# Single-row fetches of a gather divided anew between SyncE and ScalarE: 160 + 96 instead of 176 + 80, with 32-register loads on SyncE

**Trace summary.** How to read it: one execution, slowest core, us unless ns; L and a number is a source line. 1 busy time by engine, 2 the same in 40 slices (tenths; PEclk the granted TensorE clock), 3 DMA queues, 4 the chain that set the end, 5 groups by cost and what they waited for, 6 DMA issues and landing times.

```text
span 10260.2 us, 182385 instructions
## 1 busy us (share of the span) xinstructions
PE 7268.9 (71%) x29040; PEld 5568.9 (54%) x29040; DVE 5530.6 (54%) x23827; ACT 4113.2 (40%) x12195; POOL 7537.9 (73%) x7946
## 2 busy tenths in 40 slices
PE   5776767767676676776767677686776767767666
PEld 4555555555555554555555555564555545555455
DVE  4555555555555555555555555555555555555553
ACT  2443434334344343434434334343443434434333
POOL 3777777777777777777777777777777777777776
PEclk7888888889888888888888888888888888888888
DMA  2334333333333333333333433334333333333333
GB/s 78 109 109 115 109 115 109 109 110 109 114 107 113 107 109 112 107 114 105 109 113 108 115 107 109 112 107 115 106 109 112 109 115 106 109 111 109 110 109 93
DMA packets 494019, 1116.18 MB, mean 109 GB/s; under 512 B 180372, under 2 KB 230036, under 8 KB 492437
## 3 DMA queue, kind: packets, MB, share of 16 engines
q0 software_dynamic: 380928, 1040.70, 35.3%
q1 hardware_dynamic: 85012, 52.90, 1.9%
q10 hardware_dynamic: 26880, 10.57, 0.5%
HBM read 1099.19 MB, written 4.19 MB: 108 GB/s over the span
## 4 chain that ended last, share of the span: by engine, by line
SPq 37%; issue 16%; PE 13%; ACTq 12%; ACT 9%; DVE 9%; DMA 3%; DVEq 0%
SPq L290 28%; ACTq L703 10%; SPq L284 9%; ACT diag L677 5%; PE bank L480 4%; PE bank L493 3%; ACTq L697 2%; DMA sp_at<-last_at 1%; PE bank L455 1%; PE bank L496 1%; DMA last_rows<-table 1%; ACT L668 1%; DMA out<-yb 1%; DVE yb L1049 1%; DVE pick L1010 1%
## 5 line engine op out<-in xcount | busy, mean ns | idle before, releaser
L344 POOL DMA_INDIRECT rows<-table,row_i x7936 | 7536.6, 950 | 2677.9 <-issue 2493.1
L480 PE MATMUL bank<-rows,diag 128*128 128x256 f32 x15872 | 4009.0, 416 | 1182.3 <-ACT kv L683 1167.8
L480 PEld LDWEIGHTS bank<-rows,diag 128*128 128x128 f32 x15872 | 3348.4, 213 | 1836.1 <-issue 1187.2
L677 ACT ACTIVATE diag<-ident,wgt 128x128 f32<-128x128 f32 x8192 | 2443.4, 389 | 45.6 <-issue 42.2
L683 ACT ACTIVATE kv<-bank 128x256 f32<-128x256 f32 x512 | 196.7, 384 | 4378.9 <-issue 2942.9
L968 DVE MAX8 half<-bank 128x8 f32<-128x128 f32 x1024 | 253.8, 289 | 1989.6 <-PE bank L465 1966.2
L493 PE MATMUL bank<-kT,qT 128*128 128x128 f32 (+3 forms) x1024 | 540.0, 623 | 184.3 <-DVE kT L1045 184.3
L711 ACT ACTIVATE prob<-bank,nrow 128x128 f32<-128x128 f32 (+3 forms) x512 | 270.1, 528 | 824.3 <-DVE nrow L1033 824.3
L1010 DVE TENSOR_TENSOR pick<-bank,pos 128x864 f32<-128x864 f32 x512 | 541.2, 1057 | 17.6
L1013 DVE TENSOR_TENSOR pick<-pick,bank 128x864 f32<-128x864 f32 x512 | 539.3, 1053 | 17.8
L1016 DVE TENSOR_REDUCE row_f<-pick 128x16 f32<-128x864 f32 x512 | 539.0, 1053 | 17.7
(11 more groups left out here) (134 smaller groups left out, 8527.1 us busy)
## 6 DMA issues: line engine op xcount, KB each, us to landing
last_rows<-table SPq DMA_DIRECT2D x22528, 1.0 KB
last_rows<-table ACTq DMA_DIRECT2D x10240, 1.0 KB
rows<-table,row_i POOLq DMA_INDIRECT x7936
adj_sb<-adjT SPq DMA_DIRECT2D x16, 1024.0 KB, 6.3
xb<-x_in SPq DMA_DIRECT2D x16, 256.0 KB
out<-yb SPq DMA_DIRECT2D x15, 256.0 KB
w_sb<-w SPq DMA_DIRECT2D x2, 1024.0 KB
sp_at<-last_at SPq DMA_DIRECT2D x128, 0.7 KB
```

Source lines behind the costliest of these rows:

```text
L344: pool.indirect_dma_start(rows[:, GROUP * ring + k, :], None, table, bass.IndirectOffsetOnAxis(ap=row_i[:, par, t, GROUP * g + k:GROUP * g ...
L480: last = mm(kv_ps[:, 0:2 * D], diag[:, t % 2, k, :], row, start=(k == 0), stop=(k == TOPK - 1))
L677: last = A(diag[:, t % 2, k, :], ident[:, :], ACT.Copy, scale=wgt[:, par, t, k:k + 1])
```

**Starting point.**

| | us | share of the span |
|---|---|---|
| time, median of 3 | 10256.72 (10249.86 to 10279.91) | |
| profiled execution: time / span | 10262.42 / 10260.2 | |
| GpSimd (POOL) busy | 7537.9 | 73% |
| TensorE (PE) busy | 7268.9 | 71% |
| VectorE (DVE) busy | 5530.6 | 54% |
| ScalarE (ACT) busy | 4113.2 | 40% |
| chain that ended last: SyncE's queue (SPq), lines 290 and 284 | | 28% and 9% |
| chain that ended last: ScalarE's queue (ACTq), lines 703 and 697 | | 10% and 2% |

**Reference program.**

```python
kv_scores, indices = _pk(x, Wq_pk, pk_keys)            # 16 scores and 16 row numbers per token and head
ind = indices + offsets[None, None, :, None]           # offsets: head * 128 * 128
k = jnp.einsum('bnhk,bnhkd->bnhd', kv_scores, keys_table[ind])
v = jnp.einsum('bnhk,bnhkd->bnhd', kv_scores, values_table[ind])
sim = jnp.einsum('bihd,bjhd->bhij', q, k)              # then causal softmax, times v, times Wo
```

**Patch.** SyncE takes 160 rows in 5 loads of 32 registers instead of 176 rows in 11 loads of 16. ScalarE takes 96 rows instead of 80, still in chunks of 16, now two in each of tiles 0, 1 and 2 (before: one, two, two). SyncE's loads of the next batch and its store of the last one stay behind the 32nd and the 64th of its rows.

```diff
-CHUNK = 16
-SP_CHUNKS = 11
-ACT_CHUNKS = SINGLE * P // CHUNK - SP_CHUNKS
-ACT_FIRST = SP_CHUNKS * CHUNK // SINGLE
-ACT_CHUNKS_OF_TILE = [(0,), (1, 2), (3, 4), ()]
+SP_CHUNK, SP_CHUNKS = 32, 5
+ACT_CHUNK, ACT_CHUNKS = 16, 6
+ACT_FIRST = SP_CHUNK * SP_CHUNKS // SINGLE
+ACT_CHUNKS_OF_TILE = [(0, 1), (2, 3), (4, 5), ()]
...
             def last_chunk(par, c):
                 _, at = nc.values_load_multi_w_load_instructions(
-                    sp_at[0:1, par, c * CHUNK:(c + 1) * CHUNK], engines=(mybir.EngineType.SP,),
+                    sp_at[0:1, par, c * SP_CHUNK:(c + 1) * SP_CHUNK], engines=(mybir.EngineType.SP,),
...
-                for r in range(CHUNK):
-                    p, k = divmod(c * CHUNK + r, SINGLE)
+                for r in range(SP_CHUNK):
+                    p, k = divmod(c * SP_CHUNK + r, SINGLE)
                     sp.dma_start(last_rows_bytes[p:p + 1, par, k, :],
...
-                        if (h, c) == (0, 1):
+                        if (h, c) == (0, 0):
                             if not last:
                                 load_adj(b + 1)
...
-                        if (h, c) == (0, 3) and not last:
+                        if (h, c) == (0, 1) and not last:
                             load_x(b + 1)
...
-                    act_at[0:1, par, c * CHUNK:(c + 1) * CHUNK], engines=(mybir.EngineType.Activation,),
+                    act_at[0:1, par, c * ACT_CHUNK:(c + 1) * ACT_CHUNK], engines=(mybir.EngineType.Activation,),
...
-                for r in range(CHUNK):
-                    p, k = divmod(SP_CHUNKS * CHUNK + c * CHUNK + r, SINGLE)
+                for r in range(ACT_CHUNK):
+                    p, k = divmod(SP_CHUNKS * SP_CHUNK + c * ACT_CHUNK + r, SINGLE)
                     act.dma_start(last_rows_bytes[p:p + 1, par, k, :],
```

More of the change, by code:

```diff
@@ L127, in program @@
         last_at = sb("last_at", [P, 2, SINGLE], U32)
-        sp_at = sb("sp_at", [1, 2, SP_CHUNKS * CHUNK], U32)
-        act_at = sb("act_at", [1, 2, ACT_CHUNKS * CHUNK], U32)
+        sp_at = sb("sp_at", [1, 2, SP_CHUNKS * SP_CHUNK], U32)
+        act_at = sb("act_at", [1, 2, ACT_CHUNKS * ACT_CHUNK], U32)
         diag = sb("diag", [P, 2, TOPK, P])
```

**Predicted.** The prediction took a serial loop per head, ScalarE's fetches, its copy, then TensorE's next tile, as the bound. From 10257 us it added 750 for the chunk and took off 354 and 15: about 10640 us, between 10450 and 10760.

**After the run.** Slower: a run takes 4.1% more time than it did.

The changed kernel takes 10666.6 us (median of 4, 10646.26 to 10690.55) against 10258.5 us (median of 4): slower by 4.1% (ratio 1.0408, 95% interval 1.0387 to 1.0428).

The account below looks back on a forecast made before the run.

Parts of the forecast that it names:

- The sum: Whole kernel: 10257 + 750 - 354 - 15 = about 10640 us; slower was given 0.84.
- The loop: ScalarE and TensorE, per head: TensorE combines tile t+1 only after ScalarE's copy of tile t, issued behind its row fetches.
- The price of a chunk: ScalarE, tile 0: 16 added fetches with their load cost about 6.4 us a head, 819 us over 128 heads.
- The discount: Tile 0: 750 us taken instead of 819, as some copies wait for TensorE or VectorE anyway.
- Nothing later in the head takes that back: Rest of the head: none of the added 6.4 us returns, since tiles 1 and 2 end on ScalarE too.
- The 354 us: SyncE's part, 70.75 us a head, shrinks at least 6.4 us, returning at most TensorE's single-row wait, 354.2 us.
- The 15 us behind the last head: End of the run: SyncE's shorter part returns some 15 us more behind the last head.
- no longer the limit once the loop is slower: GpSimd, 7536.6 us busy and 2493.1 us between issues, hardly waits and stops being the limit with the slower loop.
- The way to the other side: Rival: SyncE's 70.75 us sets the head's period, ScalarE's chunk hides, GpSimd becomes the floor, about 10150 us; faster given 0.11.

**Why the change is slower, and where the prediction was right and wrong.**

**The main cause.** The kernel became 4.1% slower because ScalarE got a second chunk of 16 row fetches in tile 0 of every head, ahead of the copy that TensorE's next tile waits for. With that chunk added alone, SyncE left with all its 176 rows, the kernel took 10678.2 us, ratio 1.0422 (1.0404 to 1.0439), as long as the full change (10666.6 us, ratio 1.0408, 1.0387 to 1.0428). With the same six chunks on ScalarE, but the sixth in tile 3, where ScalarE waits for TensorE anyway, it took 10113.1 us. So it is neither the number of fetches nor the engine that issues them, but the place in ScalarE's order.

**The sum, near in part by luck.** The prediction was 10640 us, from 750 us added by the chunk, less 354 us for TensorE's wait for the single rows and 15 us at the end. The total is off by 27 us, 0.25%. Both sides of the sum were too small, though. Taken from copy to copy in the two profiles, the stretch from one head's copy of tile 3 to the next head's copy of tile 0, in which the new chunk stands, grew by 869.5 us over the run; the stretch from the copy of tile 2 to that of tile 3 shrank by 438.0 us; all the rest shrank by 20.1 us. That makes the 411.4 us by which the span grew.

**The loop, right.** It said that a tile's copy starts only behind ScalarE's fetches and that TensorE's next tile starts only behind the copy. In the changed kernel TensorE was done with a tile 0 at 5054.72 us, ScalarE's 32nd fetch ended at 5064.91, the copy began at 5065.03 and TensorE's next tile at 5065.66, for which 4.57 us of idle are put down to the copy. All 384 copies of tiles 0 to 2 wait on issuing, 3897.8 us in all against 2942.9 us before.

**The price of a chunk, too low.** The prediction put 16 fetches with a register load at 6.4 us a head, 819 us in all, and took 750 because some copies of tile 0 wait for other engines anyway. The 6.4 us were worked out from 28 fetches and one load in tile 1, 10.43 us, less 13 fetches of 0.31 us, so they pay for 15 fetches; for 16 the same row gives 6.7. The 869.5 us are 6.8 us a head, 120 us more than the 750. The discount had little ground: before, only 15 of the 128 copies of tile 0 waited for TensorE, 53.6 us in all.

**"Nothing later in the head takes that back", wrong for tile 3.** It held for tiles 1 and 2: ScalarE's idle time ahead of their copies stayed as it was (1254.1 and 1258.8 us, 1247.0 and 1242.7 us). In tile 3 half of the chunk came back, 438.0 us. Of these, 351.9 us are TensorE's wait for the single rows, which fell from 354.2 to 2.3 us, and 63.1 us are its four products with these rows, which became faster without the wait (194.7 to 131.6 us in all); the other 23 us were not traced.

**The 354 us, a wrong reason.** The prediction credited them to SyncE, whose shorter part would return them. That part did get shorter, from 70.75 to 60.76 us in one head of each kernel (at least 6.4 us were predicted). But SyncE's relief returned next to nothing here: with the chunk added and SyncE not relieved at all, TensorE's wait for the single rows fell from 354.2 to 49.5 us by itself, and the time was 10678.2 us against 10666.6 us with the relief, a difference inside the intervals. The chunk made the average head longer, from about 79 us to about 82 us from copy to copy, and so hides SyncE's 74.55 us a head; SyncE merely waits longer for its row numbers (468.1 us before, 860.8 us with the chunk alone, 2002.6 us in the changed kernel). The term had about the right size for a cause that was there without SyncE's relief. Nor would the relief be worth 354 us where ScalarE is left alone: with SyncE cut to 160 rows, ScalarE left with its 80 and the 16 rows between fetched by one plain DMA from fixed places, the kernel took 10112.4 us, 140 us less than before, since GpSimd then carries 59% of the chain that ended last. The 15 us behind the last head did not come: from the copy of its tile 0 to the end passed 67.4 us before and 68.9 us after.

**GpSimd, right.** It was said to be no longer the limit once the loop is slower. It isn't in the chain that ended last of the changed kernel, and its wait for row numbers rose from 153.5 to 542.4 us.

**The way to the other side, refuted.** It was that SyncE sets the head's period, that the chunk hides, and that GpSimd's floor, about 10150 us, is then the time. The floor is there: the kernel with SyncE relieved alone and the one with the sixth chunk in tile 3 end at 10112.4 and 10113.1 us, and the prediction's price for it was 38 us too high. But the chunk does not hide in tile 0; it hides in tile 3.

**The loads of 32 registers.** On SyncE one takes 2.13 us (median) and one of 16 takes 1.23 us, so twice the registers cost 1.7 times the time, and five loads of 32 save 1.7 us a head over ten of 16. The same division with loads of 16 took 10644.6 us, ratio 1.0384 (1.0366 to 1.0401): an effect of the load's size on the time can't be seen.

The Trainium skill's page "DMA: Bandwidth & Descriptors", section "Issuing engines are not separate DMA queues", says that issuing from several engines at once only saves the sequencer's time for starting a DMA, and calls that usually small beside the DMA. For one fetch this case's trace agrees: 15 of them follow each other on ScalarE in 4.64 us, 0.31 us each, while in one head of the kernel before 1.80 us pass from the issue of the last row until TensorE can use it. But the issues on one engine add up: 32 rows of 1 KB, with a register load between them, hold ScalarE for 12.16 us, and of that issuing the loss is made.

**What to carry to other kernels.**

Before moving DMA issues to an engine that also computes, read in its timeline what stands behind them: if the next instruction starts the moment the last issue ends and another engine waits for it, each issue costs its full time there, and only slack later in the round gives some of it back (here 438 of 869.5 us). A few places later in the order the same issues may be free. When two engines take turns at holding up a loop, a wait that ends is not a gain of the relief: make the relief alone and the load alone, since either can make it vanish. And look for the next floor before pricing a relief; here GpSimd's start-to-start spacing, times the count, capped 354 us at 140.

**What the runs showed of the hardware that was not expected.**

```profile
5047.60:5054.80 7.20, 7.20 (x34) 1.00 0.38 108
```

```profile
5065.60:5067.60 2.00, 1.94 (x5) 0.50 0.40 106
5067.60:5069.60 2.00, 2.00 (x9) 0.76 0.32 98
5069.60:5071.60 2.00, 2.00 (x11) 1.00 0.46 130
```

At 0.50, which is 1.2 of 2.4 GHz, five matmuls are done in the time of eleven at full clock, and the combine takes 8.59 us instead of 7.07. The Trainium skill's page "TensorE: Matmul & The Clock Gate", section "Part 1: The HAM clock gate (the "warmup" mystery)", has the clock at half after the array stood idle, which these rows agree with.

All heads together show the same. In front of tile 0's combine TensorE has no idle gap in 127 of 128 heads of either kernel, and the mean clock in it stays (0.945 before, 0.949 after). In front of tile 1's, its wait for the copy grew from 119.8 to 769.2 us, and the mean clock in it fell from 0.966 to 0.792. Over the run the 15872 matmuls of the combine grew from 4009.0 to 4300.8 us. This hardly reached the end: the combines of tiles 1 and 2 took 211 and 92 us longer, but they lie under ScalarE's fetches, and the time from tile 0's copies to tile 1's and from tile 1's to tile 2's did not grow (2150.1 to 2132.4 us and 2134.8 to 2124.5 us in all). The run's mean clock does not tell the combine's time: with the sixth chunk in tile 3 it was 0.862, above the 0.844 of the kernel before, and the same matmuls still took 4170.1 us.

A wait can thus cost more than its length. In one head of the kernel before, the four products with the single rows follow a wait of 6.57 us for them and take 2.07 us at a clock of 0.50; in the next head they follow no wait and take 1.03 us.

```profile
4828.48 2.07 PE L480 MATMUL bank<-last_rows,diag 128*128 128x256 f32 x4 [6.57 <-DMA last_rows<-table]
...
4906.16 1.03 PE L480 MATMUL bank<-last_rows,diag 128*128 128x256 f32 x4
```
